# Layer-norm mean moved from the activations into a rank-one matmul term, the normalising moved behind the projection, and the transpose copies moved to ScalarE

**Profile.** How to read it: one execution, slowest core, us unless ns; L and a number is a source line. 1 busy time by engine, 2 the same in 40 slices (tenths; PEclk the granted TensorE clock), 3 DMA queues, 4 the chain that set the end, 5 groups by cost and what they waited for, 6 DMA issues and landing times.

```text
span 2872.6 us, 36556 instructions; the slowest of 8 cores (2861.0 to 2872.6 us)
## 1 busy us (share of the span) xinstructions
PE 2257.1 (79%) x12933; PEld 1193.3 (42%) x12933; DVE 1179.9 (41%) x2357; ACT 499.7 (17%) x1026; POOL 61.6 (2%) x102
## 2 busy tenths in 40 slices
PE   1788888888888866676777888889798899888873
PEld 0233333333333333343444554545455555555541
DVE  2555656656556435334343333232423322323333
ACT  1010110100101011121221222222222222222220
POOL 0000000000000000000000000000000000000000
PEclk7889888888888987787888989999899999999986
DMA  9752533434333161022042252443535353553610
GB/s 191 146 118 99 131 118 117 132 122 121 101 112 118 59 205 44 15 96 80 30 162 88 74 204 91 147 140 139 182 111 203 143 215 123 210 179 133 226 38 15
DMA packets 75171, 357.56 MB, mean 124 GB/s; under 512 B 8832, under 2 KB 25728, under 8 KB 43248
## 3 DMA queue, kind: packets, MB, share of 16 engines
q1 hardware_dynamic: 50048, 276.84, 27.6%
q0 software_dynamic: 24944, 78.38, 11.5%
HBM read 324.51 MB, written 58.72 MB: 133 GB/s over the span
## 4 chain that ended last, share of the span: by engine, by line
PE 59%; DVE 24%; issue 5%; ACT 4%; DVEq 4%; another core or an unknown queue 2%; ACTq 1%; DMA 1%; POOL 0%; POOLq 0%
PE psS L255 29%; PE psBig L255 27%; DVE s_xhat L469 4%; DVE s_xtmp L463 4%; DVEq L149 3%; DVE s_xov L704 3%; DVE s_sm L686 2%; DVE s_sm L689 2%; DVE s_xovT L718 2%; PE psT L713 2%; PE psX L255 2%; ACT s_sm L696 1%; DVE s_x1buf L778 1%; ACTq L149 1%
## 5 line engine op out<-in xcount | busy, mean ns | idle before, releaser
L255 PE MATMUL psS<-s_qtile,s_ktile 128*128 128x256 bf16 x4352 | 592.5, 281 | 118.9 <-ACT s_ptb L1013 55.6
L255 PE MATMUL psBig<-s_vtile,s_ptb 128*128 128x512 bf16 x2176 | 580.4, 391 | 48.4 <-DVE s_ptb L1018 30.0
L255 PEld LDWEIGHTS psS<-s_qtile,s_ktile 128*128 128x128 bf16 x4352 | 400.7, 100 | 201.5 <-issue 145.5
L1013 ACT ACTIVATE s_ptb<-psS,s_cst 128x256 bf16<-128x256 f32 x544 | 258.6, 475 | 652.5 <-PE psS L255 639.5
L255 PE MATMUL psBig<-s_xhat,s_wk 128*128 128x512 bf16 x1024 | 289.4, 453 | 62.1 <-DVE s_kstg L492 62.1
L255 PEld LDWEIGHTS psBig<-s_vtile,s_ptb 128*128 128x128 bf16 x2176 | 214.6, 100 | 208.4 <-issue 73.7
L255 PE MATMUL psBig<-s_wv,s_xhat 128*128 128x512 bf16 x1024 | 223.6, 379 | 0.0
L704 DVE TENSOR_SCALAR s_xov<-s_astg,s_sm 128x1024 bf16<-128x1024 f32 x64 | 52.0, 812 | 411.3 <-ACT s_sm L700 411.3
L255 PEld LDWEIGHTS psBig<-s_xhat,s_wk 128*128 128x128 bf16 x1024 | 113.0, 113 | 247.1 <-issue 170.3
L492 DVE CAST s_kstg<-psBig 128x512 bf16<-128x512 f32 x192 | 132.7, 691 | 130.4 <-PE psBig L255 121.7
L713 PE MATMUL psT<-s_identb,s_xov 128*128 128x128 bf16 x512 | 49.9, 256 | 158.8 <-DVE s_xov L704 158.7
(11 more groups left out here) (127 smaller groups left out, 1444.3 us busy)
## 6 DMA issues: line engine op xcount, KB each, us to landing
s_ktile<-kscr SPq DMA_DIRECT2D x88, 1024.0 KB, 5.7
s_vtile<-vscr SPq DMA_DIRECT2D x88, 1024.0 KB, 5.1
s_xs<-xkvC SPq DMA_DIRECT2D x16, 2048.0 KB, 14.2
s_xsbf<-xkvC POOLq DMA_DIRECT2D x16, 1024.0 KB, 16.4
s_xs<-xqC SPq DMA_DIRECT2D x8, 2048.0 KB, 17.5
kscr<-s_kstg SPq DMA_DIRECT2D x16, 1024.0 KB, 3.9
vscr<-s_vstg SPq DMA_DIRECT2D x16, 1024.0 KB, 4.4
s_x0g<-xq POOLq DMA_DIRECT2D x16, 1024.0 KB, 6.4
```

What stands on the lines that cost most here:

```text
L255: return lambda t: t.matmul(out=o, lhsT=l, rhs=r, start=start, stop=stop)
L1013: P.op("act", lambda e, psSm=psSm, m=m: e.activation(out=pt_ap(m), in_=psSm[:, 0:256], func=AF.Exp, scale=SCALE, bias=cst[:, 1:2]), reads= ...
```

**Timings so far.**

| | before |
|---|---|
| time, median of 2 runs | 2887.79 us (2874.76 to 2900.83) |
| the profiled execution's own time | 2874.14 us |
| span of its slowest core | 2872.6 us |
| TensorE matmul busy | 2257.1 us (79%) |
| VectorE busy | 1179.9 us (41%) |
| ScalarE busy | 499.7 us (17%) |
| chain that ended last | TensorE 59%, VectorE 24%, issue 5%, ScalarE 4% |

**Computes.**

```python
x = x + _layernorm(attn(_layernorm(x), ...))
x = x + _layernorm(ffn(_layernorm(x), ...))
# attn, on n = 8192 tokens of 1024 features, 4 batches, one head:
q, k, v = x @ Wq, x @ Wk, x @ Wv
att = softmax(where(causal, q @ k.T / 32, -inf))
out = layer_norm(att @ v + v, gamma, beta) @ Wfc + bfc
# ffn: a 1024x1024 base layer, a shared low-rank term, and the two best of six low-rank experts
```

**Change tried.** Since sum over i of W[i,o] * (x[i,t] - mu[t]) * r[t] is the projection of x * r less mu[t] * r[t] times the column sum of W, `xhat` becomes x * r alone, and each projected tile gets one more matmul, of one row, that adds the negative column sums times the row mu * r. The column sums are made once per weight by TensorE (`plan_cw`). `p0_xhat` of slab t+1 goes behind the projection of slab t. In `transpose8` of the second stage the copies out of PSUM go from VectorE to ScalarE.

```diff
+            def plan_cw(wten, crow, wkey, ckey):
+                for h in range(2):
+                    for i in range(NCH):
+                        P.op("pe", MM(
+                            psX[0:1, 0:512], onescol[:],
+                            wten[:, i * D + h * 512: i * D + (h + 1) * 512],
+                            i == 0, i == NCH - 1),
+                            reads=["onescol", wkey], writes=["psX"])
+                    P.op("dve", lambda e, crow=crow, h=h: e.tensor_scalar_mul(
+                        out=crow[0:1, h * 512:(h + 1) * 512],
+                        in0=psX[0:1, 0:512], scalar1=-1.0),
+                        reads=["psX"], writes=[ckey])
...
                 P.op("dve", lambda e: e.tensor_mul(
                     out=r_mr[0:1, 0:512], in0=rmu, in1=rrr),
                     reads=["r_mu", "r_r"], writes=["r_mr"])
+                P.op("dve", lambda e: e.tensor_copy(out=rmrb,
+                                                    in_=r_mr[0:1, 0:512]),
+                     reads=["r_mr"], writes=[f"r_mrb{buf}"])
...
-                P.op("pe", MM(psS[0][:, 0:512], onesf[:], r_mr[0:1, 0:512],
-                              True, True),
-                     reads=["onesf", "r_mr"], writes=["psS0"])
                 for i in range(NCH):
-                    xt = xtmp0 if i % 2 == 0 else xtmp1
-                    xtk = f"xtmp{i % 2}"
-                    P.op("dve", lambda e, i=i, xt=xt: e.tensor_mul(
-                        out=xt[:],
+                    P.op("dve", lambda e, i=i: e.tensor_mul(
+                        out=xhat[:, buf * NCH * 512 + i * 512:
+                                 buf * NCH * 512 + (i + 1) * 512],
                         in0=xs32[:, xo + i * 512: xo + (i + 1) * 512],
                         in1=psS[1][:, 0:512]),
                         reads=[f"xs{buf}", "psS1"],
-                        writes=[xtk])
-                    P.op("dve", lambda e, i=i, xt=xt: e.tensor_sub(
-                        out=xhat[:, buf * NCH * 512 + i * 512:
-                                 buf * NCH * 512 + (i + 1) * 512],
-                        in0=xt[:],
-                        in1=psS[0][:, 0:512]),
-                        reads=[xtk, "psS0"],
                         writes=[f"xhat{buf}_{i}"])
...
+                    P.op("pe", MM(psBig[:, (o % 4) * 512:(o % 4 + 1) * 512],
+                                  crow[0:1, o * 128:(o + 1) * 128], rmrb,
+                                  False, True),
+                         reads=[ckey, f"r_mrb{buf}"], writes=[bank])
...
+                        P.op("pe", MM(psBig[:, bs:bs + 512],
+                                      rmrb[0:1, s4 * 128: s4 * 128 + 128],
+                                      cwv[0:1, h * 512:(h + 1) * 512],
+                                      False, True),
+                             reads=[f"r_mrb{buf}", "cwv"], writes=[bank])
...
                 p0_rows(slabs[0])
+                plan_cw(wk, cwk, "wk", "cwk")
                 p0_xhat(slabs[0])
+                plan_cw(wv, cwv, "wv", "cwv")
                 for t in range(nsl):
...
                     if t + 2 < nsl:
                         p0_dma_xs(slabs[t + 2])
-                    if t + 1 < nsl:
-                        p0_xhat(slabs[t + 1])
                     p0_proj(slabs[t])
+                    if t == 0:
+                        plan_cw(wq, cwq, "wq", "cwq")
                     if t >= 1 and epiw:
                         epiw.pop(0)()
                         if len(epiw) >= 10:
                             epiw.pop(0)()
+                    if t + 1 < nsl:
+                        p0_xhat(slabs[t + 1])
...
             for i in range(NCH):
-                P.op("dve", lambda e, i=i, qb=qb: e.tensor_copy(
+                P.op("act", lambda e, i=i, qb=qb: e.activation(
                     out=xovT[:, i * GQ + qb * 128: i * GQ + qb * 128 + 128],
-                    in_=psT[:, i * 128:(i + 1) * 128]),
+                    in_=psT[:, i * 128:(i + 1) * 128], func=AF.Copy),
                     reads=["psT"], writes=[f"xovT{qb}"])
```

More of the change, by code:

```diff
@@ L343, in _plan @@
             wv = sb0("wv", [128, NCH * D], BF16)
+            cwq = sb0("cwq", [1, D], BF16)
+            cwk = sb0("cwk", [1, D], BF16)
+            cwv = sb0("cwv", [1, D], BF16)
             xs32 = sb0("xs32", [128, 2 * NCH * 512], F32)
@@ L355, in _plan @@
             r_mr = sb0("r_mr", [1, 512], F32)
+            r_mrb = sb0("r_mrb", [1, 1024], BF16)
             hold_r = sb0("hold_r", [1, 512], F32)
-            hold_m = sb0("hold_m", [1, 512], F32)
-            xtmp0 = sb0("xtmp0", [128, 512], F32)
-            xtmp1 = sb0("xtmp1", [128, 512], F32)
+            hold_m = sb0("hold_m", [1, 512], BF16)
+            def plan_cw(wten, crow, wkey, ckey):
[10 more added lines that the diff above has]
+                        reads=["psX"], writes=[ckey])
             def p0_dma_xs(sl):
@@ L407, in p0_rows @@
                 if is_q:
+                    rmrb_ = r_mrb[0:1, buf * 512:(buf + 1) * 512]
                     P.op("dve", lambda e: e.tensor_copy(
@@ L410, in p0_rows @@
                         reads=["hold_r0", "hold_r1"], writes=["r_r"])
-                    P.op("dve", lambda e: e.tensor_copy(
-                        out=r_mr[0:1, 0:512], in_=hold_m[0:1, 0:512]),
-                        reads=["hold_m0", "hold_m1"], writes=["r_mr"])
+                    P.op("dve", lambda e, rmrb_=rmrb_: e.tensor_copy(
+                        out=rmrb_, in_=hold_m[0:1, 0:512]),
+                        reads=["hold_m0", "hold_m1"], writes=[f"r_mrb{buf}"])
                     return
@@ L417, in p0_rows @@
                 rrr = r_r[0:1, 0:512]
+                rmrb = r_mrb[0:1, buf * 512:(buf + 1) * 512]
                 P.op("dve", lambda e: e.tensor_scalar_mul(
@@ L481, in p0_proj @@
                                     buf * NCH * 512 + (i + 1) * 512]
+                rmrb = r_mrb[0:1, buf * 512:(buf + 1) * 512]
                 wten = wq if is_q else wk
                 wkey = "wq" if is_q else "wk"
+                crow = cwq if is_q else cwk
+                ckey = "cwq" if is_q else "cwk"
                 for o in range(NCH):
@@ L489, in p0_proj @@
                             wten[:, i * D + o * 128: i * D + (o + 1) * 128],
-                            xh(i), i == 0, i == NCH - 1),
+                            xh(i), i == 0, False),
                             reads=[wkey, f"xhat{buf}_{i}"], writes=[bank])
+                    P.op("pe", MM(psBig[:, (o % 4) * 512:(o % 4 + 1) * 512],
+                                  crow[0:1, o * 128:(o + 1) * 128], rmrb,
+                                  False, True),
+                         reads=[ckey, f"r_mrb{buf}"], writes=[bank])
                     P.op("dve", lambda e, o=o: e.tensor_copy(
@@ L522, in p0_proj @@
                                 wv[:, i * D + h * 512: i * D + (h + 1) * 512],
-                                i == 0, i == NCH - 1),
+                                i == 0, False),
                                 reads=[f"xhat{buf}_{i}", "wv"],
                                 writes=[bank])
+                        P.op("pe", MM(psBig[:, bs:bs + 512],
[3 more added lines that the diff above has]
+                             reads=[f"r_mrb{buf}", "cwv"], writes=[bank])
                         P.op("dve", lambda e, s4=s4, h=h, bs=bs:
```

**Predicted.** In the projection stage TensorE was taken as the engine that should never wait. Terms of -80 (recovered waits), +36 (one-row matmuls, net), +18 (column sums) and zero (copies) gave -26 us: 2860 us predicted, range 2800 to 2905 us.

**Effect.** The edit saved 3.2% of the run time.

The changed kernel takes 2794.9 us (median of 11 runs), and over undisturbed runs 0.9683 of the time before (95% interval 0.9654 to 0.9713): faster by 3.2%.

What follows compares the result with a forecast made beforehand.

Steps and rivals of the forecast that it cites:

- What is recovered in the projection stage, forecast 80 us: Projection stage: halved normalising, put behind the projection, recovers about 80 of 230 us of TensorE waits and slow matmuls.
- 230 us of waits and slow matmuls: Projection, before: TensorE waits of 58.5 us (row) and 59.4 + 20.1 us (K, Q evictions), plus about 92 us slow matmuls.
- 112 us idle: Projection: TensorE still waits for eight multiplies, 4 us in 16 slabs and 6 us in the other eight.
- The row chain ahead of the first eviction: Projection: the row chain now precedes the first eviction, counted within the 4 or 6 us left idle per slab.
- The 40 us of slow matmuls: Projection: 40 us of slow matmuls after waits were expected to remain, of about 92 us before.
- the 92 us of before: Projection, before: K at 0.282 us and Q at 0.279 us per matmul against V's 0.218 us, together about 92 us.
- 34 us for the dropped broadcasts: Projection: 48 passes of the dropped FP32 broadcast at 0.70 us saved, 34 us.
- The one-row matmuls, forecast 70 us: Projection: 320 added one-row matmuls of 0.218 us cost 70 us, net 36 us after the dropped broadcast.
- The start, forecast +18 us: Kernel start: weight column sums add about 18 us, TensorE lacking weights and the first normalisation standing behind the sums.
- The copies, forecast zero: Attention stage: 512 copies move to ScalarE at 340 ns; 0.9 us longer per group against earlier normalisation, counted as zero.
- The way it could have been slower: Attention copies take 475 ns, all 64 groups on the path (+128 us), projection gaining only what it pays: about 3010 us.

**Why the prediction was right in its direction and wrong in its sizes.**

The forecast was a small gain, 26 us, with "within 2%" as the likeliest outcome at 0.65 and "faster" at 0.27. The direction was right. The gain was 83.5 us between the profiled executions, 3.2% by the ratio, and the median of 2794.9 us lies just below the forecast range of 2800 to 2905 us.

The main cause of the gain: TensorE waits less for work that stands in VectorE's queue, in three places whose gains add up to 78.8 of the 83.5 us. Folding the mean into the projection halved the normalising and dropped one broadcast: with the new order in both, the projection stage took 971.6 us without the fold and 822.4 us with the fold but without its one-row matmuls, 149.2 us less. The one-row matmuls took 117.5 us back, net about 32 us. Putting the normalising behind the projection was worth 22.2 us on top of the fold. Moving the copies to ScalarE was worth 23.9 us. The profile names the first two as waits: in the projection TensorE waited 144 us for evictions and rows before, and 38 us for the multiplies after.

Step by step:

- **What is recovered in the projection stage, forecast 80 us.** This was the term with the largest error. Of 230 us of waits and slow matmuls, the forecast left 112 us idle (4 us in each of sixteen slabs, 6 us in each of the other eight) and 40 us slow. The trace of the changed kernel has 38 us of waits for the multiplies: 2.3 to 3.2 us in a slab that no statistics precede, 0.8 to 1.2 us in the others. The forecast had the projection wait for the pass of eight multiplies as a whole, less what the statistics cover; the timeline has the projection's first eight matmuls running between the multiplies, 0.78 us apart. The row chain ahead of the first eviction, which the forecast counted, cost nothing: no eviction is waited for. The 40 us of slow matmuls were about right: by busy time per matmul, K and Q have some 45 us of them above V's 0.241 us, so about half of the 92 us of before went, and the granted clock from 120 to 820 us rose from 0.86 to 0.95. With 34 us for the dropped broadcasts and 18 us lost at the start, the forecast had the stage 96 us shorter before it paid for the one-row matmuls; without them the stage was 54.9 + 117.5 = 172.4 us shorter.
- **The one-row matmuls, forecast 70 us.** They were priced as any matmul of 512 columns, 0.218 us. Without them the stage was 117.5 us shorter, 0.37 us each, although TensorE then waited 17.4 us for evictions; a group of nine lasts 0.42 us longer than one of eight. The trace shows the weights of one row loading only 0.44 us after the load before; padded with zeros to 128 rows, the same matmuls had loads 0.11 us apart from the one before, and the stage was 59.5 us shorter. The Trainium skill, "TensorE: Matmul & The Clock Gate", section "The mechanism", says that a weight load overlaps with matmuls in flight only when it goes to another group of rows, and earlier in the section that a load into a background weight buffer is pulled ahead as well. The first rule alone does not fit the trace: loads of 128 rows, all for the same rows, do run ahead, eight of them within 1.41 us while their matmuls run for 1.90 us, and it is the load with another number of rows that is late. What in the chip makes it late, no run shows.
- **The start, forecast +18 us.** The first K eviction began at 94.7 us instead of 105.3 us, 10.6 us earlier. The column sums do run ahead of the first projection; but with the new order alone, without the fold and its column sums, the first K eviction began at 90.0 us, since it no longer stood behind the normalising of the second slab. So the order gave 15.3 us, and the fold took only 4.7 us of them back. It took no more because the weights were there earlier, at 62.1 us instead of 69.3 us, while the load of the third slab, which waits for the first normalising, was issued at 78.7 us instead of 46.2 us. That the later load made way for the weights is likely, but was not tested by itself. The timeline of the changed kernel has the two lines:

```profile
62.13 0.56 POOL L392 DMA_DIRECT2D s_xsbf<-xkvC  x1 [57.19 <-DMA s_wq<-wq]
...
78.70 0.33 SPq L381 DMA_DIRECT2D s_xs<-xqC  x1
```

- **The copies, forecast zero.** Two effects were named that were to cancel: 0.9 us more for each group of eight copies, and an earlier start of the next normalisation. They don't cancel: letting the second normalisation start before the copies of the first half are done was worth 60.7 us, and the slower copies on ScalarE cost 36.8 us. As long as the copies were VectorE's own, the next normalisation stood behind them and so waited for TensorE's transposes as well. VectorE's timeline before the change shows it:

```profile
1944.90 0.81 DVE L704 TENSOR_SCALAR s_xov<-s_x1buf,s_sm 128x1024 bf16<-128x1024 f32 x1 [0.87 <-ACT s_sm L700]
1946.90 2.30 DVE L718 COPY s_xovT<-psT 128x128 bf16<-128x128 bf16 x8 [1.19 <-PE psT L713]
1949.29 0.69 DVE L686 BATCH_NORM_STATS2 s_sm<-s_x1buf 128x6 f32<-128x512 f32 x1
...
1951.91 0.81 DVE L704 TENSOR_SCALAR s_xov<-s_x1buf,s_sm 128x1024 bf16<-128x1024 f32 x1 [0.88 <-ACT s_sm L700]
```

  The Trainium skill, "TensorE: Matmul & The Clock Gate", table at the top, calls VectorE's and ScalarE's queues strictly first in, first out; the trace agrees, for here VectorE sat idle 1.19 us until the transposes were done and began the next statistics (L686) only behind the copies, while in the changed kernel it began them 0.09 us after the first result. With the copies put back on VectorE TensorE waited 158.4 us for normalised tiles, and 118.0 us with them on ScalarE.
- **The way it could have been slower, 475 ns a copy with all 64 groups on the path.** A copy took 278 ns, and the projection gained far more than it paid.

Two errors of opposite sign hid each other in the projection: the recovery was 1.8 times the forecast (172.4 against 96 us), and the price of the one-row matmuls 1.7 times. That the direction came out right was in part luck: with the recovery as forecast and the price as measured, the projection stage would have become about 21 us longer.

**What to carry to other kernels.**

Look at what stands in an engine's queue ahead of the instruction that another engine waits for. Halving that work can pay, and so can giving a blocking operation to another queue, even when it runs slower there (here 278 instead of 224 ns a copy, and 23.9 us gained). Where one engine's operations arrive one by one, count the matmuls that run between them before calling the whole pass a wait. Price an extra matmul by the distance to its neighbours in the place where it will stand. Where it has fewer rows than they, try it padded to the same shape: here that was worth another 59.5 us.

**What was not expected of the hardware.**

A bf16 matmul of one row and 512 columns, as the ninth of a group of 128-row matmuls, stretched the group from 1.73 us (eight at 0.216 us) to 2.15 us; the same matmul with 127 rows of zeros stretched it to 1.94 us. Of the 117.5 us that the one-row matmuls cost, 59.5 us were their shape. Only one row and 128 rows were tried; where between them the cost changes stays open.
